# A transformer layer: the PV matmuls in the middle of the beat, the side tasks behind ST3

### Which function is being tuned?

```python
# x: (8, 512, 128); 16 heads of width 8; 8 experts, 2 chosen for each token
x = x + attention(layernorm(x))      # softmax(Q K^T / sqrt(8)) V, then Wo
def ffn(t):                          # on layernorm(x)
    logits = t @ Wr.T + br
    top_v, top_i = top_k(logits, 2); w = softmax(top_v)
    o = relu(t @ W1[e].T + b1[e]) @ W2[e].T + b2[e]     # for the chosen experts e
    return layernorm(t + sum(w * o)) * gamma + beta
x = x + ffn(layernorm(x))
```

### What does the change do?

TensorE makes PV between ST1 and S2, where the side task stood. The side task, with both halves of V and O, stands behind ST3, where PV stood, and the late tasks LOGITS and COUNTS follow it. ScalarE takes every early side task behind its fourth exponential; before, it took all but V behind the third.

```diff
@@ ScalarE, beat(T)
-                    if g == 2:
-                        for kind, of in early_tasks(T):
-                            if kind != "V":
-                                take_side(kind, of)
                     if g == 3:
                         for kind, of in early_tasks(T):
-                            if kind == "V":
-                                take_side(kind, of)
+                            take_side(kind, of)
@@ TensorE, beat(T)
                 scores_t(T, 1)
-                for kind, of in early_tasks(T):
-                    side(kind, of)
+                values(T)
                 scores(T, 2)
                 scores_t(T, 2)
                 scores(T, 3)
                 scores_t(T, 3)
                 for kind, of in early_tasks(T):
+                    side(kind, of)
                     second_half(kind)
-                values(T)
                 for kind, of in late_tasks(T):
                     side(kind, of)
```

### Where does the old version spend its time?

One profiled execution on the slowest core, in us unless ns is written; L12 is line 12 of the kernel. 1 busy time (PEld: TensorE's weight loads), 2 busy tenths in 40 slices (PEclk: granted clock), 3 DMA queues, 4 the chain that ended last, 5 costly groups with the idle time before them and its releaser, 6 DMA issues. The chain is left out here.

```text
span 806.6 us, 13340 instructions
## 1 busy us (share of the span) xinstructions
PE 633.8 (79%) x3718; PEld 395.1 (49%) x3718; DVE 494.8 (61%) x1319; ACT 450.3 (56%) x945; POOL 255.7 (32%) x461
## 2 busy tenths in 40 slices
PE   3257999998999999899899899798209999999200
PEld 2135555553544554455455455343109888888200
DVE  3068888876876877778678678562204444444383
ACT  4026687775785786586586576475104444444042
POOL 5010010114025024022221311313544565555386
PEclk9999999999999999999999999899559999999755
DMA  1484113023113103112211301000032222222352
GB/s 26 140 270 130 42 51 90 22 61 91 37 45 103 41 21 116 31 41 77 72 26 56 107 22 42 27 1 11 17 88 82 62 64 62 66 63 61 104 160 70
DMA packets 54216, 54.47 MB, mean 68 GB/s; under 512 B 8287, under 2 KB 37515, under 8 KB 54165
## 3 DMA queue, kind: packets, MB, share of 16 engines
q1 hardware_dynamic: 48372, 44.19, 19.4%
q0 software_dynamic: 4416, 8.53, 3.1%
q10 hardware_dynamic: 1376, 1.13, 0.5%
HBM read 29.01 MB, written 24.81 MB: 67 GB/s over the span
## 5 line engine op out<-in xcount | busy, mean ns | idle before, releaser
L636 DVE TENSOR_REDUCE mneg<-s_psum 128x1 f32<-128x512 f32 x512 | 325.6, 685 | 106.9 <-PE s_psum L802 88.8
L540 ACT ACTIVATE pt<-st_psum 128x512 f32<-128x512 f32 x512 | 281.3, 598 | 136.1 <-PE st_psum L817 126.0
L802 PE MATMUL s_psum<-ks,qs 128*128 128x512 f32 x512 | 233.2, 460 | 40.0 <-DVE mneg L636 29.4
L817 PE MATMUL st_psum<-qs,ks 128*128 128x512 f32 x512 | 203.6, 401 | 5.5 <-ACT pt L540 3.7
L802 PEld LDWEIGHTS s_psum<-ks,qs 128*128 128x128 f32 x512 | 97.6, 191 | 164.8 <-DVE mneg L636 104.3
L887 PE MATMUL pv_psum<-pt,vst 128*16 128x512 f32 x1024 | 136.8, 608 | 0.0
L817 PEld LDWEIGHTS st_psum<-qs,ks 128*128 128x128 f32 x512 | 97.1, 191 | 28.7 <-ACT pt L540 13.4
L1111 ACT ACTIVATE hid<-h_psum,b1c 128x256 f32<-128x256 f32 x144 | 57.3, 473 | 70.1 <-PE h_psum L1227 70.1
L1061 POOL DMA_INDIRECT results<-res,goal_now x72 | 71.6, 994 | 34.9 <-issue 34.9
L1234 PE MATMUL y_psum<-w2t,hid 128*128 128x128 f32 x576 | 72.3, 278 | 0.0
L1234 PEld LDWEIGHTS y_psum<-w2t,hid 128*128 128x128 f32 x576 | 67.9, 191 | 0.9
(11 more groups left out here) (160 smaller groups left out, 710.5 us busy)
## 6 DMA issues: line engine op xcount, KB each, us to landing
parts<-high SPq DMA_DIRECT2D x32, 256.0 KB, 3.0
ks<-parts SPq DMA_DIRECT2D x128, 48.0 KB
qs<-parts SPq DMA_DIRECT2D x128, 48.0 KB
lot<-sent SPq DMA_DIRECT2D x37, 132.0 KB
parts<-low SPq DMA_DIRECT2D x16, 256.0 KB, 3.1
got<-results SPq DMA_DIRECT2D x16, 256.0 KB, 3.2
xres<-in_L_attn_x_dram SPq DMA_DIRECT2D x8, 256.0 KB, 6.6
pt<-in_L_ffn_W_dram SPq DMA_DIRECT2D x1, 2048.0 KB, 15.7
```

Of the source, the lines that this page charges most:

```text
L540: nc.scalar.activation(pt[:, n % PT_SLOTS, g, :], st_psum[:, k % ST_BANKS, :], ACT.Exp, scale=SCALE).then_inc(exp_done, 1)
L636: nc.vector.tensor_reduce(mneg[:, (n // 4) % 2, at:at + 1], s_psum[:, k % S_BANKS, :], AX_X, ALU.max, negate=True).then_inc(max_done, 1)
L802: mm(s_psum[:, k % S_BANKS, :], qs[:, c, P * (n % 4):P * (n % 4) + P], ks[:, c, g, :], start=True, stop=True).then_inc(s_made, 1)
L817: mm(st_psum[:, k % ST_BANKS, :], ks[:, c, g, P * (n % 4):P * (n % 4) + P], qs[:, c, :], start=True, stop=True).then_inc(st_made, 1)
```

### How long did it take before?

| what | value |
|---|---|
| median of 3 runs | 810.85 us |
| profiled execution, its span | 808.36 us, 806.6 us |
| busy share of the span | TensorE 79%, VectorE 61%, ScalarE 56%, GpSimd 32% |
| S matmuls (L802) from 200 to 500 us | 305, four to a beat |
| VectorE maxima (L636), mean of one | 685 ns |
| ScalarE exponentials (L540), mean of one | 598 ns |
| mean granted TensorE clock | 0.935 |

### Did it help?

New time over old: 1.0347, so slower.

The change made the kernel slower: 840.37 us median (837.16 to 843.12, 10 runs) against 811.55 us (807.73 to 816.69, 10 runs), a ratio of 1.0347 with a 95% interval of 1.0317 to 1.0378. The profiled execution took 842.36 us, its span is 839.5 us.

What follows compares the result with a forecast made beforehand. The prediction took TensorE to bound the attention stage. It set 12 + 2 us gained against 17 us lost, within the reading's error, took back a little more, and forecast no real change: 809 us, range 797 to 822.

Steps and rivals of the forecast that it cites:

- PV's wait for its bank's copy: In beats of K and X2T, PV waits for the PV copy behind a later ScalarE side copy: 0.3 us in 16 beats, 5 us.
- the 12 us to be won from TensorE's waits for a maximum and for side operands: Over all 128 score beats these TensorE waits come to 19 us; about 12 us of it was expected back.
- 14 us gained and 17 lost: Whole-kernel sum: 12 us from waits plus 2 from a joined V or O block, against 12 at SHIFT and 5 at PV.
- the 5 us taken back: After the sum, the forecast took back "a little more" and named 809 us, no real change.
- TensorE bounds the stage: Attention stage: TensorE busy 74.97 of 80 us, so only its idle time can be won, about 30 us at most.
- a beat without a side task is only turned by half a beat: Such beats keep the same two runs of four matmuls and one PV gap of about 1.05 us.
- VectorE gets more room: At the turn of the beat, VectorE's extra work behind the fourth maximum has about 1 us more room.
- LOGITS and COUNTS behind SHIFT wait about 0.8 us: Directly behind SHIFT in its PSUM bank, they make TensorE wait for SHIFT's copy and cast, 16 times: 12 us lost.
- the named way to slower: Shift rows' transfer, started about 2 us later, arrives after its ST wants it: 32 times 0.5 us, 825 us; slower by over 1%: 0.28.

### Why was the prediction wrong?

The forecast was 809 us, no real change, with a range of 797 to 822 us; the kernel took 840.4. Three steps of its sum failed: PV's wait for its bank's copy was put at 5 us and came to 14.2; the 12 us to be won from TensorE's waits for a maximum and for side operands came mostly from waits that were the stall at GpSimd's scatters; and that stall, with the half clock that goes with it, got no term, though the change made it longer: 13.3 us instead of 11.3 for the two beats it falls in. The sum itself, 14 us gained and 17 lost, gives 814 us; no reason stands for the 5 us taken back. Beats are counted within a batch of 16: beat 0 has SHIFT and LOGITS, beat 4 SHIFT and COUNTS, beat 15 X2T, and GpSimd's eight row scatters of a batch start in beat 7 and run to beat 9 or 10. The length of a beat goes from its first S to the next beat's, as a mean over five batches.

**The main cause.** PV in the middle of the beat costs time: with PV alone moved, and the side tasks left between ST1 and S2, the kernel took 861.4 us, 49 us more than before; moving the side tasks behind ST3, the other half of the change, takes 21 us of that back (the side tasks moved without PV were not run). What remains, 29 us, has two parts, told apart by spreading GpSimd's eight row scatters over seven beats in both kernels, which leaves 780.7 us before and 800.9 us after. About 20 us therefore lie outside the scatters' stall. Some two thirds of them are beats 0 and 4 of a batch (4.6 to 6.8 us and 4.2 to 5.5 us, less about 0.8 us a batch that other beats gain), where TensorE now waits for ScalarE: PV for the copy of the PV bank, LOGITS and COUNTS for SHIFT's cast. Those waits are 16.9, 5.0 and 4.3 us in the changed kernel with spread scatters. In the changed kernel as it is they make up the growth of the two beats: 1.67 and 0.72 us in beat 0, which grew by 2.15, and 0.42 and 0.71 us in beat 4, which grew by 1.36. The rest lies at both ends: the first two batches, the last, and the beats behind the last score beat, which take 26.9 us instead of 23.8. The other 9 us go with a stall that both kernels have while the scatters run, and that is longer after the change: beats 9 and 10 of a batch took 13.3 us instead of 11.3 in that mean, though in the last batch 11.5 instead of 14.2.

**Right in part: TensorE bounds the stage, and a beat without a side task is only turned by half a beat.** TensorE stayed the busiest engine, 72.3 of 80 us, and beats 2 and 11 to 14 kept their lengths (beat 2: 3.47 us in both). But the one beat of a batch without a side task, beat 7, grew from 3.04 to 3.49 us, as the Q task now stands right ahead of it.

**Partly right: VectorE gets more room, 14 us back in all.** Beats 1, 3, 5, 6 and 15 became 0.3 to 0.4 us shorter each, beats 7 and 8 0.45 and 0.3 us longer: 0.9 us a batch, some 6 us over the kernel. The largest row that the gain was priced from, 7.7 us of waits for a maximum in 300 us, was nearly all stall: with the scatters spread in the kernel before it fell to 1.1 us. After the change, with the scatters as they were, it rose to 18.5.

**Right in size: LOGITS and COUNTS behind SHIFT wait about 0.8 us.** They waited 0.72 us each. That this would be their price was not shown: with SHIFT alone put back in the middle the kernel took 828.4 us, 12 us less, but beats 0 and 4 gave only 0.66 us a batch and beats 9 and 10, with the scatters' stall, 1.8 us. In beat 4 SHIFT then waited 0.65 us itself, for VectorE to take K out of the side bank.

**Mis-sized: PV's wait for its bank's copy, put at 0.3 us in 16 beats, 5 us.** It was 1.67 us in beat 0 and 0.42 in beat 4, 14.2 us from 60 to 560 us. The forecast counted one ScalarE side copy ahead of the PV bank's copy; in the beat of X2T there are three, 0.60, 0.65 and 0.65 us. Nor can this wait be priced by itself: with the copy moved ahead of them it fell to 1.6 us, and the kernel took 837.7 us, only 2.7 less. ScalarE's exponentials then came later and LOGITS waited 0.91 us; behind that the granted clock was 0.63 over 4 us, and a PV took 1.82 us instead of 1.05.

**Missed: the stall at the scatters, and that the change moves its start.** VectorE's cast that lets the scatters go stands behind the fourth maximum and the Q part. After the change it came 5.56 us after its beat's first S instead of 4.42. With that one cast moved ahead of the Q part (3.83 us) the changed kernel took 822.8 us, 17.6 less; with this, SHIFT in the middle and the PV bank's copy early it took 810.3 us, as before the change. This is not an account of the loss, because the same cast moved in the kernel before made that 0.45% slower: there the clock fell to half in five of six stalls instead of three. The split of 20 and 9 us comes from the spread scatters, not from the cast.

**Not what happened: the named way to slower, shift rows that arrive late, 32 times 0.5 us.** From 200 to 500 us TensorE waited for them once, 0.7 us.

**Missed: the clock.** In one batch of the changed kernel TensorE stood 2.46 us behind a stall of beats 9 and 10, with shorter idle pieces of 0.51 and 0.69 us ahead of that; within the long piece the granted clock fell to 0.50, the lower of the two levels, 1.2 GHz, and in the 4 us behind it a PV took 1.91 us instead of 1.05. The Trainium skill, page "TensorE: Matmul & The Clock Gate", section "Part 1: The HAM clock gate (the "warmup" mystery)", says that the array runs at 1.2 GHz after idleness and at 2.4 GHz when busy; the trace agrees, with those 1.91 and 1.05 us. From 60 us to the last score beat the clock stood at half for 13.7 us before and 34.1 us after the change, and not at all with the scatters spread, in either kernel. At the ratio of the two PV times the 20 us more at half clock cost at most some 9 us, an estimate. The nine kernels whose scatters stand back to back have 54 such stalls: where the clock stayed full, in 14 of them, beats 9 and 10 took 9.3 to 11.1 us, where it fell, in 40, 10.9 to 14.3. In the kernel before it fell in three batches of six, after the change in all six. Whether half clock makes the stall long or a long stall brings half clock, no run separates.

What stays open: why the other engines get TensorE's results late while the scatters run; why SHIFT in the middle shortens that stall; and what decides in which batches the clock falls.

### What carries over to other kernels?

Before a block moves within a beat, list for each of its operands all that the producing engine does ahead of that operand in program order, in the beats with the most side work, not in a plain one; an engine that is only 70% busy can still be the one that is waited for in those beats. A wait that is removed alone may come back one step later, or as half clock, so price waits in one beat together. And look first for a stall that both versions share: spreading the scatters was worth 30 us in the kernel before, as much as the whole change cost.

### What did the runs show of the hardware that was not expected?

Eight indirect row scatters of GpSimd, one each 1.26 us, hold up other engines that do not wait for them. In the changed kernel the S block of 269.60 us was taken by VectorE at 275.11 us, 2.1 us after the last scatter had been issued, though VectorE was idle for 3.96 us; ScalarE came back at 275.14 us, in the same moment. With two scatters in their beat and one in each of the six behind it the stall is gone: 6.95 us for the two beats instead of 11.27, and 780.7 us instead of 810.8. The runs show that the back-to-back scatters make the stall, not by what path.
